# A graph-attention and expert block on one core: the repair of each step's row one step later, and one trip moved behind the last rows

**Trace summary.** The page is one execution under the profiler, slowest core; times in us unless marked ns, Lnnn a source line. Parts: engine busy times, 40 slices in busy tenths (PEclk is TensorE's granted clock), DMA queues, the critical chain, the costliest instruction groups (busy, mean ns, idle before and its releaser), DMA issues.

```text
span 3216.1 us, 21950 instructions
## 1 busy us (share of the span) xinstructions
PE 1007.5 (31%) x4867; PEld 678.2 (21%) x4867; DVE 2164.1 (67%) x4009; ACT 775.5 (24%) x1568; POOL 1287.9 (40%) x1234
## 2 busy tenths in 40 slices
PE   6777774996211029385546000000000000000000
PEld 3454553664111016254434000000000000000000
DVE  6999889999999399877779541663343133322688
ACT  4555552442110004243333000000000001000344
POOL 0000000000000577400070777777777767773760
PEclk8777666998555559687877555555555555555555
DMA  2223239921000213111121212104121101312467
GB/s 65 69 75 77 67 114 396 130 78 49 0 0 0 31 20 91 41 57 51 47 51 33 36 18 23 26 7 42 17 22 18 22 7 18 41 17 79 136 210 233
DMA packets 259507, 202.36 MB, mean 63 GB/s; under 512 B 101592, under 2 KB 207445, under 8 KB 258902
## 3 DMA queue, kind: packets, MB, share of 16 engines
q1 hardware_dynamic: 189766, 114.21, 14.1%
q0 software_dynamic: 46336, 44.61, 8.7%
q10 hardware_dynamic: 23314, 42.60, 4.0%
HBM read 94.51 MB, written 107.07 MB: 63 GB/s over the span
## 4 chain that ended last, share of the span: by engine, by line
POOL 29%; DVE 23%; PE 16%; issue 12%; DVEq 11%; DMA 5%; ACT 3%; ACTq 1%; SPq 0%; POOLq 0%
POOL sb_rows_g L769 26%; PE bank L1009 5%; DVE sb_xi L1662 5%; DVE sb_xi L1655 5%; PE bank L999 5%; DVEq L1671 4%; PE bank L925 2%; DVE sb_inv L1360 2%; DVE sb_hid_y L1495 2%; DVEq L1391 1%; PE bank L988 1%; DMA out_x<-sb_y_new 1%; DVEq L1381 1%; DVE sb_stats L1333 1%; PE bank L1006 1%
## 5 line engine op out<-in xcount | busy, mean ns | idle before, releaser
L769 POOL DMA_INDIRECT sb_rows_g<-scr_node,sb_srcs x1024 | 1082.6, 1057 | 312.0 <-issue 312.0
L1662 DVE TENSOR_TENSOR sb_xi<-sb_xi 128x512 f32<-128x512 f32 (+2 forms) x852 | 427.0, 566 | 70.7 <-ACT sb_xi L1158 57.0
L1910 DVE TENSOR_TENSOR sb_score<-sb_rows_g,sb_df 128x256 f32<-128x256 f32 x16 | 10.9, 682 | 447.9 <-DMA sb_rows_g<-scr_node,sb_srcs 447.4
L999 PE MATMUL bank<-sb_tnT_in,sb_w 128*128 128x512 f32 x512 | 244.7, 632 | 95.9 <-ACT sb_xi L1163 43.1
L1009 PE MATMUL bank<-sb_w,sb_hid_y 128*128 128x128 f32 x2048 | 262.6, 281 | 0.0
L1655 DVE TENSOR_TENSOR sb_xi<-sb_xi 128x1024 f32<-128x1024 f32 (+2 forms) x258 | 243.3, 943 | 27.9 <-ACT sb_xi L1163 10.9
L1009 PEld LDWEIGHTS bank<-sb_w,sb_hid_y 128*128 128x128 f32 x2048 | 238.2, 191 | 29.0 <-issue 29.0
L769 POOL DMA_INDIRECT sb_hid_y<-scr_level,sb_row_at x8 | 8.3, 1040 | 586.2 <-DVE sb_row_at L1419 584.0
L1656 DVE TENSOR_TENSOR sb_xi<-sb_xi 128x1024 f32<-128x1024 f32 (+2 forms) x258 | 242.7, 941 | 0.0
L1181 ACT ACTIVATE sb_hid_y<-bank,sb_b1c 128x512 f32<-128x512 f32 x256 | 164.2, 691 | 245.5 <-PE bank L999 243.8
L1204 ACT ACTIVATE sb_keep<-sb_drop 128x1280 f32<-128x1280 f32 x16 | 20.3, 1269 | 785.3 <-DVE sb_drop L1937 785.3
(11 more groups left out here) (336 smaller groups left out, 2023.9 us busy)
## 6 DMA issues: line engine op xcount, KB each, us to landing
scr_expert_out<-sb_y_new ACTq DMA_DIRECT2D x64, 512.0 KB, 3.6
sb_y_in<-scr_expert_out SPq DMA_DIRECT2D x32, 1024.0 KB, 6.9
scr_state<-sb_zeros POOLq DMA_DIRECT2D x6, 4096.0 KB, 54.3
sb_rows_g<-scr_node,sb_srcs POOLq DMA_INDIRECT x1024
scr_state<-sb_state SPq DMA_DIRECT2D x16, 768.0 KB, 3.3
scr_tnT<-sb_tnT SPq DMA_DIRECT2D x34, 256.0 KB, 2.0
sb_tnT_in<-scr_tnT ACTq DMA_DIRECT2D x34, 256.0 KB, 2.6
sb_xa<-in_x SPq DMA_DIRECT2D x64, 128.0 KB, 2.6
```

The costliest lines, as they stand in the source:

```text
L769: pool.indirect_dma_start(to, None, table, bass.IndirectOffsetOnAxis(ap=index, axis=0), **kw).then_inc(s, 16)
L999: pe.matmul(bank[n % 4][:, :], w1[:, e, a * P:(a + 1) * P], tnT_in[:, u], start=TR, stop=TR).then_inc(hid_psum, 1)
L1662: last = dve.tensor_tensor(vb[:, :, d, :, c], va[:, :, d, :, 0], va[:, :, d, :, 1], ALU.min if c == d else ALU.max)
```

**Old kernel.**

| what | value |
|---|---|
| median of 3 runs | 3215.69 us (3215.02 to 3230.9) |
| the profiled execution's own time | 3217.83 us |
| its span, first to last instruction | 3216.1 us |
| POOL busy | 1287.9 us (40% of the span) |
| DVE busy | 2164.1 us (67%) |
| PE busy, ACT busy | 1007.5 us (31%), 775.5 us (24%) |

**Computes.**

```python
h = (x_flat @ W_gat).reshape(M, HEADS, NUM_EXPERTS)
e = leaky_relu(a_src[src] + a_dst[dst], 0.2)
e_max = segment_max(e, dst); ee = exp(e - e_max[dst])
agg = segment_sum(h[src] * (ee / (denom[dst] + 1e-16)), dst) + b_gat
scores = layernorm(agg).reshape(M, HEADS, NUM_EXPERTS).mean(1)
topk_s, topk_i = top_k(scores, 2); w = softmax(topk_s)
out = sum over the 4 experts of gate * (gelu(x @ W1 + b1) @ W2 + b2)
```

**Patch.** The repair of step k's rows moves one step back: `fetch_fix(k-2)` and `store_fix(k-2)` stand in halves (k, 0) and (k, 1) from step 2 on, `mend(k-2)` with them, and `fix_i` and `cprev` get two buffers. `chain_runs` and SP's `carries` stay where they were. The last two repairs, and the trip with the read-back of `node`, move behind the last half of POOL, ACT, DVE and SP.

```diff
@@ SP, half and behind it
-                        carries(k - 1)
+                        carries(k - 1, 1 - b)
...
-                if (j, u) == (-2, 1):
-                    sp.wait_ge(own_stored, 32)
-                    sp.wait_ge(trip_over, put_back[0])
-                    sp.nop(nofuse=True)
-                    put(node[:, :, :], own_d[0:M].rearrange("(d j) f -> j d f", j=P), own_back)
...
-            carries(tail + 1)
+            sp.wait_ge(own_stored, 32)
+            sp.wait_ge(trip_over, put_back[0])
+            sp.nop(nofuse=True)
+            put(node[:, :, :], own_d[0:M].rearrange("(d j) f -> j d f", j=P), own_back)
+            carries(tail + 1, 1)
@@ POOL, half and behind it
-                if (j, u) == TRIPS_AT:
-                    pool.wait_ge(own_stored, 32)
-                    pool.wait_ge(trips_ready, 1)
-                    trips = pool.value_load(trips_i[0:1, 0:1], min_val=1, max_val=EDGES)
-                    with pool.Fori(0, trips) as t:
-                        trip(t)
-                if some(k):
+                if not isinstance(k, int) or k > 1:
                     if u == 0:
-                        fetch_fix(k - 1)
+                        fetch_fix(k - 2, b)
                     else:
-                        store_fix(k - 1)
+                        store_fix(k - 2, b)
...
-            fetch_fix(tail + 1)
-            store_fix(tail + 1)
+            pool.wait_ge(own_stored, 32)
+            pool.wait_ge(trips_ready, 1)
+            trips = pool.value_load(trips_i[0:1, 0:1], min_val=1, max_val=EDGES)
+            with pool.Fori(0, trips) as t:
+                trip(t)
+            for b in (0, 1):
+                fetch_fix(tail + b, b)
+                store_fix(tail + b, b)
@@ ACT, behind the last half (its TRIPS_AT block is removed, and half does fix_exponentials(k - 2) from k = 2 on)
+            act.wait_ge(trips_ready, 1)
+            trips = act.value_load(trips_i[0:1, 0:1], min_val=1, max_val=EDGES)
+            with act.Fori(0, trips) as t:
+                act.wait_ge(trip_scored, t + 1)
+                act.activation(trip_e[:, :, :], trip_e[:, :, :], ACT.Exp).then_inc(trip_weighed, 1)
+            fix_exponentials(tail)
             chain_exponentials(tail + 1)
@@ DVE, chain_runs, mend, half and behind it (its TRIPS_AT block is removed)
-                if some(k):
-                    dve.wait_ge(fix_stored, 16 * k)
+                if not isinstance(k, int) or k > 1:
+                    dve.wait_ge(fix_stored, 16 * (k - 1))
...
                 dve.wait_ge(fix_got, 16 * (k + 1))
+                if some(k):
+                    dve.wait_ge(fix_stored, 16 * k)
...
                     if u == 0:
-                        chain_runs(k - 1)
-                    else:
-                        mend(k - 1)
+                        chain_runs(k - 1, 1 - b)
+                    elif not isinstance(k, int) or k > 1:
+                        mend(k - 2, b)
...
-            chain_runs(tail + 1)
+            trips = dve.value_load(trips_i[0:1, 0:1], min_val=1, max_val=EDGES)
+            with dve.Fori(0, trips) as t:
+                trip(t)
+            mend(tail, 0)
+            chain_runs(tail + 1, 1)
             dve.memset(agg_parts[:, :, :, 0], -BIG)
             dve.memset(agg_parts[:, :, :, 1:], 0.0).then_inc(agg_cleared, 1)
-            mend(tail + 1)
+            mend(tail + 1, 1)
```

More of the change, by code:

```diff
@@ L65 @@
 SORTED_BY = {(0, 1): 4, (1, 0): 9, (1, 1): 14}
-BLOCKS_AT, RANK2_AT, RANK3_AT, OWN_AT, TRIPS_AT = (2, 0), (2, 1), (3, 0), (3, 1), (-2, 0)
+BLOCKS_AT, RANK2_AT, RANK3_AT, OWN_AT = (2, 0), (2, 1), (3, 0), (3, 1)
 MAX_PAIRS = COLS // (4 * T)
@@ L182, in metaformer_block @@
         fix_f = sb("fix_f", [P, 4])
-        fix_i = sb("fix_i", [P, 1], I32)
+        fix_i = sb("fix_i", [P, 2], I32)
         carry = sb("carry", [P, 3, HEADS])
@@ L262, in metaformer_block @@
         chain_e = sb("chain_e", [HEADS, 2, P], F32, edge)
-        cprev = sb("cprev", [P, ST], F32, edge)
+        cprev = sb("cprev", [P, 2, ST], F32, edge)
         fixs = sb("fixs", [P, ST], F32, edge)
@@ L657, in half, with carries @@
                 second_list(j, u)
-            def carries(k):
+            def carries(k, b):
                 sp.wait_ge(chain_ready, k + 1)
@@ L662, in carries @@
                 sp.wait_ge(chain_stored, 16 * (k + 1))
-                put(cprev[:, :], chain_d, cprev_loaded)
+                put(cprev[:, b], chain_d, cprev_loaded)
             def second_list(j, u):
@@ L846, in trip, with fetch_fix, store_fix @@
                 pool.nop(nofuse=True).then_inc(trip_over, 1)
-            def fetch_fix(k):
+            def fetch_fix(k, b):
                 pool.wait_ge(fix_placed, k + 1)
                 pool.nop(nofuse=True)
-                gather(fixs[:, :], state_d, fix_i[:, :], fix_got, EDGES - 1)
-            def store_fix(k):
+                gather(fixs[:, :], state_d, fix_i[:, b:b + 1], fix_got, EDGES - 1)
+            def store_fix(k, b):
                 pool.wait_ge(fix_ready, k + 1)
                 pool.nop(nofuse=True)
-                scatter(state_d, fix_i[:, :], fixo[:, :], fix_stored, EDGES - 1)
+                scatter(state_d, fix_i[:, b:b + 1], fixo[:, :], fix_stored, EDGES - 1)
             def half(k, u, j, pair, b):
@@ L1230, in half @@
                     act.activation(hx[:, 0:2], hx[:, 0:2], ACT.Exp).then_inc(own_weighed, 1)
[L1231 to L1236, removed]
                 if some(k):
@@ L1239, in half @@
                         chain_exponentials(k - 1)
-                    else:
-                        fix_exponentials(k - 1)
+                    elif not isinstance(k, int) or k > 1:
+                        fix_exponentials(k - 2)
                 edge_exponentials(k, u)
@@ L1950, in edge_scans, with chain_runs @@
                     new_sources(k + 2, u, pair + 1, b)
-            def chain_runs(k):
+            def chain_runs(k, b):
                 dve.wait_ge(state_out[0], 16 * (k + 1))
@@ L1960, in chain_runs @@
                 dve.tensor_tensor(fix_f[:, 2:3], fix_f[:, 0:1], fix_f[:, 1:2], ALU.add)
-                if some(k):
-                    dve.wait_ge(fix_stored, 16 * k)
+                if not isinstance(k, int) or k > 1:
+                    dve.wait_ge(fix_stored, 16 * (k - 1))
                 dve.tensor_scalar(fix_f[:, 3:4], fix_f[:, 1:2], 0.0, SKIP, ALU.is_equal, ALU.mult)
                 flush()
-                dve.tensor_tensor(fix_i[:, :], fix_f[:, 2:3], fix_f[:, 3:4], ALU.add).then_inc(fix_placed, 1)
+                dve.tensor_tensor(fix_i[:, b:b + 1], fix_f[:, 2:3], fix_f[:, 3:4], ALU.add).then_inc(fix_placed, 1)
                 dve.wait_ge(tails_loaded, 32 * (k + 1))
@@ L1985, in chain_runs, with mend @@
                 flush()
-            def mend(k):
-                old, add, to = (z.rearrange("p (h j) -> p h j", j=PARTS) for z in (fixs, cprev, fixo))
+            def mend(k, b):
+                old, add, to = (z.rearrange("p (h j) -> p h j", j=PARTS) for z in (fixs[:, :], cprev[:, b], fixo[:, :]))
                 dve.wait_ge(fix_got, 16 * (k + 1))
+                if some(k):
+                    dve.wait_ge(fix_stored, 16 * k)
                 dve.tensor_copy(fixe[:, 0], old[:, :, 0])
```

**Outcome.** The edit saved 1.3% of the run time.

| | before | after |
|---|---|---|
| median of 4 runs, us | 3219.99 (3215.02 to 3230.9) | 3183.23 (3176.01 to 3193.01) |
| ratio, 95% interval | | 0.9873 [0.9847, 0.9898] |
| profiled execution, its span, us | 3217.83, 3216.1 | 3176.01, 3174.2 |

What follows compares the result with a forecast made beforehand. POOL was taken to bound the kernel, by row gathers plus its holds. Terms -35.2 + 4.2 - 18.1 + 1.3 + 0.5 + 6.3 = -41.0 from 3217.8, less 2.1, gave 3175 us, range 3162 to 3193.

Steps and rivals of the forecast that it cites:

- The holds: POOL's waits of 261 and 80 us near steps 1 and 2: find_rows(1, 2) still waits until 1833.5, gaining only 35.2 us.
- Half (2, 1): Its gathers start while DVE has two nearby steps before it: 92.5 us instead of 88.3, costing 4.2 us.
- The trip: POOL near 2604 no longer loses 18.1 us to the trip; the two halves around it grow by 1.3.
- The tail: Behind the last row gathers: +0.5 us for trip and repair, +6.3 for the chain store behind the read-back.
- That costs next to nothing ... I take +0.5: Behind the last rows: the trip fits under the transfer of the tails, delaying chain_runs(7) by 0.5 us, bounds 0 and 6.
- So the chain store lands at R + 47.2: On SP, the read-back of node delays the chain store to 47.2 us after the last rows, from 40.9: +6.3 us.
- The prediction's own signs: Expected trace marks: POOL waits of about 85 us near 1600 and 230 at the search, 9 us or more before sb_cprev.
- The sum: Whole kernel: all terms together -41.0 us from the profiled 3217.8, then 2.1 off to the median: 3175 us.
- (a): Rival: half (2, 0)'s gathers under the sort hold it up, the flag comes 70 us later, 3245 us; chance 3%.
- (b): Rival: DVE meets the trip after the tails, so the tail takes back the trip's gain, 3199 us; chance 9%.
- (c): Rival: POOL's lead is lost elsewhere, through late samples or later halves at 92.5 us, 3217 us; chance 2%.
- (d): Rival: POOL's holds really go, 257 us, with find_rows(1, 2) not waiting, near 2960 us; chance 1%.

Runs made afterwards that it cites:

- the repair alone: Changed kernel with trip and read-back of node put back at halves (6, 0) and (6, 1), repair still a step late: 3182.33 us, 0.9867 of before.
- the two other kernels with the same head: Changed kernel with SP's read-back of node behind carries(7): 0.9905 of before; changed kernel with DVE's mend(6) behind chain_runs(7): 0.9903 of before.
- The two experiments on the search: Changed kernel with POOL's find_rows(1, 2) one half later: 3138.94 us, 0.9744 of before; two halves later: 3096.92 us, 0.962.
- the early flags: Changed kernel with each step's flags stored behind its first half instead of its second: 0.9825 of before.
- the trip alone: Kernel before with only its trip and read-back of node moved behind the last half, repair still one step behind: 0.9978 of before.

**Why the prediction was right, and where it was not.**

**The holds** (-35.2): right, in mechanism and size. After shows 37.9; the repair alone and the two other kernels with the same head show 34.2 to 34.8. The point that mattered was not to count 261 + 80 - 85 = 257 us as gain, and to look for the next item in POOL's queue. The two experiments on the search bear that out. Counted from S, the flag came 2.9 us earlier in after, and 0.1 to 0.7 later in the three others; the sum had it 0.4 earlier. (What DVE waits for at the end is SP's stores and loads, and these held 8 us that could go, as the early flags showed; the prediction took them as they were.)

**Half (2, 1)** (+4.2): 92.51 against 88.30, right; but the repair alone, which keeps its trip in the middle, has F to R longer by only 2.5.

**The trip** (-18.1 + 1.3 = -16.8): the middle as a whole came 13.4 us shorter where 12.6 were forecast. The trip's own part is 15.9 us against the repair alone, and 19.7 where the repair did not move.

**The tail** failed, as a term of 6.8 that measured 14.2, and its two steps failed differently. The step "That costs next to nothing ... I take +0.5" assumed that the trip's gathers and the fetch land as fast as in the middle of the kernel. Moved to the tail they run beside SP's flags' store (8.9 us instead of 2.4) and the read-back (10.8 instead of 3.2). With `chain_runs(7)` behind `mend(6)` on DVE, these two make some 14 of the 14.7 us by which `whole` comes later. My ends of 0 and 6 took in the count's reading, but no neighbour. The step "So the chain store lands at R + 47.2" saw the read-back rightly as something that holds up what comes behind it, and looked for that on SP alone: the first behind it was a gather of POOL's, 1 us later. The chain then came so late that its store met nothing. The prediction's own signs show it. It called itself wrong if DVE's `whole` step came after the tails had landed, and that step came at R + 47.1, some 14 us after; and the 9 us or more that it wanted ahead of `sb_cprev` were 3.3.

**The sum** kept its place because the tail's 7.4 us too few were met by 2.7 and 0.8 us more at head and middle in this execution, 3.8 ahead of the change and 1.1 behind. That is luck: three other kernels with the same head show no more than was forecast there, and the 3.8 us lie ahead of the change. The median, 8 us above the forecast, is no more than consistent with the tail's miss, given how far single runs scatter.

**The rivals.** (a), gathers that hold up the sort, is out: 1271 ns beside gathers against 1218 without, and the flag came 0.7 us later at most. The Trainium skill, "SBUF — State Buffer", section "SBUF: two separate sides", says that the loser of the two is blocked for a whole instruction. The trace does not agree for these compares: 53 ns each is far from a gather's 1.07 us. (b) is half true: the tail takes back what the trip gave, 14.7 of 15.9 us against the repair alone and 8.9 of 19.7 with the trip alone, mostly by another way than the one it named. (c) is out too: half (2, 1) took 92.5 us, but the middle as a whole came as forecast. (d) is out with the wait of 231 us.

That the trip's move is worth next to nothing here rests on the marks (1.2 us) and on two ratios that can't be told apart (0.9867 and 0.9873). Their intervals are 8 to 9 us wide to either side, so by the times alone several microseconds either way stay open.

**What to carry to other kernels.**

When an in-order queue loses a wait, look for the next item in it that waits for the same late engine: the gain is the distance to that one, and moving it gains the next. Work that is moved under a transfer "for free" brings its own transfers there: time them beside what is in flight at the new place, and follow a late one through every engine's program order, not only the queue that issued the large transfer. Where a read holds up each neighbour in turn, move it past the last dependent transfer rather than by one place.

**What the runs showed of the hardware that was not expected.**

- After a store of 128 single numbers (`scr_flags`, 0.5 KB) SP came to its next step 9.9 us after the issue (2859.57 to 2869.49). The store held up small gathers beside it, the last of three to 8.9 us; with that store gone from there, the gather took 3.2.
- The read-back of `node` in rows of 96 bytes held up a gather of 128 rows on another queue to 10.1 to 10.8 us (2.3 without it), a 12 KB store (`scr_chain`) with its landing to 9.2 to 9.5 (3.3 without), and the last scatter's landing by 5 us; SP's own next issue stood for 5.5 to 5.8 us when it came 6.4 us behind the read, and for 11.6 to 12.2 us when it came right behind it.
- Where the `agg` gathers and the loads of the mix were beside the same read, no loss showed (267.5 us from A on).
